# A two-graph GNN block on 8 cores: order of the first loads, five more warm-up transposes, work moved from VectorE to GpSimd and ScalarE

## The chip, the cores and the metric

One Trainium2 chip (trn2), all 8 NeuronCores, one launch. Each core computes 2 of the 16 graphs and holds all the weights; the cores don't talk to each other. The metric is the device time in microseconds of the slowest core, median over the runs. Cores 0 to 3 are one die, 4 to 7 the other.

## The reference

Per graph: 512 nodes, 256 features, `adj` 512x512 with few nonzero entries. Two layers, each with a residual and a layer norm:

```python
# layer 0
Xw = X @ Wv + bv;  sj = Xw @ aw[:d, 0];  si = Xw @ aw[d:, 0]
e = leaky_relu(sj[:, None, :] + si[:, :, None] + ab[0], 0.2)
alpha = A * exp(e);  T = alpha / (alpha.sum(-1) + 1e-12)
H = X @ Wk[0] + (T @ X) @ Wk[1] + (T @ T @ X) @ Wk[2] + biases
x1 = layernorm(x + relu(H))
# layer 1: H = (adj != 0), degrees from adj's first row, edge counts from H
conv(x, W, b) = D^-1 H B^-1 H^T (x @ W^T) + b
h = layer_norm(relu(conv(x1, W1, b1)), gamma, beta)
out = layernorm(x1 + conv(h, W2, b2) + x1)
```

## The kernel before, in words

Everything is float32. A product is made of three TensorE products, because each operand is split into a high part (rounded to the fast float32 format, "hi") and the rest ("lo"): hi·hi, hi·lo, lo·hi. So for each tile ScalarE makes hi (`copy`, L561) and then VectorE makes lo = value - hi (`lo_of`, L790); with 0/1 incidence matrices two products do. Each engine has one instruction list, written out by hand at the end of its block, over helpers that take a graph g (0 or 1) and a block of 128 nodes. Engines wait for each other by semaphores; an instruction that waits holds up all behind it on its engine.

TensorE's list: `keep_warm(8)`, eight transposes of the identity into a bank nobody reads; `begin_banks`, four products of K = 64 rows with the biases; `project_first` in three parts, graph 0's x times two pieces of Wk (rows 0-127, columns 0-255, then 256-511) and then rows 128-255, each part waiting for its weight piece (`wb_hi_done`, `wb_lo_done`); the score columns; `project_y2` and `project_xw`; `degrees(g)`, 16 products with 2 columns each; `hop_one`, then `hop_two` (32 and 16 triples of 256 columns per graph); `edges_of_x(g)`, which for block c waits for x1's hi and lo; `nodes_of_m`, `hidden`, `transpose_h`, `hidden_out`; `edges_of_hw`, `nodes_of_m2`. Matmuls are recorded at L267 (`product`), the warm-up at L284, `begin_banks` at L297, transposes at L279.

Loads: SyncE's queue issues, in this order, `bk`, Wk piece 0, `ab` broadcast to 128 partitions (4 bytes each), `aw`, `bv`, the three other Wk pieces, Wv, Wk[2], graph 1's x^T, four halves of adj^T, x, b1, b2. ScalarE's queue issues graph 0's x^T in three parts. adj itself is loaded over adj^T in `adj_in` once all alphas, `inc_t` and `w_col` of that graph are made.

VectorE between the hops and the edge products (L876 to L961), per graph and block: `first_hop` (rowsum, reciprocal, v), `v_part_lo`, `second_hop` (reads the bank of `hop_two`), `residual`, `statistics`, `mean`, `add_eps`, `x1_out`, `x1_part_lo`; beside them `degree_inverses` (four small instructions, each waiting for the one before) and `incidence`. GpSimd makes the rstd by a power (`inverse_root`, L1261), `double_x1`, and most of hw's lo parts (`hw_part_lo`, L1249).

The end: `nodes_of_m2` fills a bank per block; VectorE's `y_out` (L1023) scales it by dn and adds 2·x1 + b2, `statistics(2)`, `mean`, `add_eps`; GpSimd the root; ScalarE (or, for the last block, VectorE, L1036) the result; SyncE stores.

Of the kernel before, what the change touches and what calls it, by code (L numbers as in the profile page):

```python
# [6 lines left out]
P = 128  # L7
# [13 lines left out]
def gnn_resnorm(nc, x, xt, adj, adjt, wvt, bv, aw, ab, Wk, bk, w1t, b1, gamma, beta, W2, b2, out):  # L21
# [8 lines left out]
    with ExitStack() as ctx:  # L30
# [45 lines left out]
        deg, dn = sb2("deg", [P, 3, NB]), sb2("dn", [P, NB])  # L76
# [33 lines left out]
        def ut_block(ap, d, c):  # L110
# [31 lines left out]
        vcols_done, score_ps, wa_hi_done, wa_lo_done = (  # L142
            sem(n) for n in ("vcols_done", "score_ps", "wa_hi_done", "wa_lo_done"))
# [5 lines left out]
        y2_ps, xw_ps, si_ps, hop1_ps, hop2_ps, m_ps, ut_ps, z_ps, ht_ps, hw_ps, m2_ps, y_ps = (  # L149
            sem2(n) for n in ("y2_ps", "xw_ps", "si_ps", "hop1_ps", "hop2_ps", "m_ps", "ut_ps",  # L150
# [14 lines left out]
        inc_done, inc_t_done, w_steps, dn_steps, be_steps = (  # L165
            sem2(n) for n in ("inc_done", "inc_t_done", "w_steps", "dn_steps", "be_steps"))
# [6 lines left out]
        last_done = sem("last_done")  # L173
# [12 lines left out]
        V_FIRST, DN_STEPS = 3, 5  # L186
# [5 lines left out]
        def _(sp):  # L192
# [11 lines left out]
            def small_loads():  # L204
                sp.dma_start(ab_col[:, :], across(ab)).then_inc(vec_loaded, DMA)
# [12 lines left out]
            def load_adj(g):  # L218
                sp.wait_ge(alpha_done[g], NB)
                sp.wait_ge(inc_t_done[g], NB)  # L220
                sp.wait_ge(w_steps[g], 2)
# [42 lines left out]
        def _(pe):  # L264
# [21 lines left out]
            def vector_columns():  # L286
                pe.wait_ge(vec_loaded, 3 * DMA)
                nc.tensor.transpose(bank_vec, vec[:, :], ident[0:3 * DB, 0:3 * DB]).then_inc(score_ps, 1)
# [64 lines left out]
            def transpose_si(g):  # L353
# [5 lines left out]
                last.then_inc(si_ps[g], 1)  # L359
# [5 lines left out]
            def degrees(g):  # L365
# [6 lines left out]
                pe.wait_ge(w_steps[g], 2)  # L372
                for r in range(NB):
                    last = product(bank_deg[g][:, r, :], [(at(inc_t[g], e, r), w_col[g][:, e, :]) for e in range(NB)])
                last.then_inc(dn_steps[g], 1)
# [20 lines left out]
            def hop_two(g, *blocks):  # L396
                pe.wait_ge(v_done[g], V_FIRST + NB - 1)
                for r in blocks:
                    if r == NB - 1 - (g == 0):
                        pe.wait_ge(dn_steps[g], 2)  # L400
# [104 lines left out]
            keep_warm(8)  # L505
# [17 lines left out]
            hop_two(1, 0)  # L523
            degrees(1)
            hop_two(1, 1, 2, 3)
# [10 lines left out]
            transpose_h(1, 0)  # L536
            hidden(1, 1, 2)
            hidden(0, 3)
            hidden(1, 3)
            transpose_h(0, 2)  # L540
            hidden_out(0, 0)
            hidden_out(1, 0)
            transpose_h(1, 1)
            hidden_out(0, 1)
            transpose_h(1, 2)
            transpose_h(0, 3)
            transpose_h(1, 3)
# [787 lines left out]
```

## Time and profile before

| | us |
|---|---|
| median of 3 runs (128.41 to 134.57) | 129.09 |
| the profiled execution | 129.62 |
| its spans, cores 0 to 7 | 126.4, 126.5, 127.0, 127.1, 127.8, 125.3, 127.4, 127.5 |
| TensorE busy on core 4 | 114.6 (90%) |
| VectorE busy | 92.5 (72%) |
| ScalarE busy | 61.5 (48%) |
| GpSimd busy | 21.9 (17%) |

The span runs from a core's first instruction to its last. The profiled execution took 129.62 us, 1.8 us more than the longest span (core 4). Unless a row says otherwise, rows are of core 4.

### The profile page before, as it was taken

Reading aid. Unit: us, or ns where it says so; the run is one execution under the profiler, and the core shown is the slowest. Engines: PE = TensorE matmul, PEld = TensorE weight load, DVE = VectorE, ACT = ScalarE, POOL = GpSimd, SP = SyncE. Lnnn points to the kernel's source line nnn. Section 1 sums busy time; section 2 is a strip of 40 time slices with the busy share of each in tenths; the row PEclk is TensorE's granted clock in tenths of the full one; section 3 lists DMA queues with packets and bytes.
Section 4 is the critical chain, followed back from the end, with each engine's and each line's share of the span. In section 5 each row is a group of like instructions: output and inputs, shape, how many; then the busy total and the mean of one; then the engine's idle time right before and its main releaser. Section 6 shows DMA issues by size and latency. Waiting matters only on the chain.

```text
span 127.8 us, 2819 instructions; the slowest of 8 cores (125.3 to 127.8 us)
## 1 busy us (share of the span) xinstructions
PE 114.6 (90%) x779; PEld 103.8 (81%) x779; DVE 92.5 (72%) x264; ACT 61.5 (48%) x127; POOL 21.9 (17%) x31
## 2 busy tenths in 40 slices
PE   4795999899999999999499999999999999999900
PEld 4485887867799999999399877888899998999900
DVE  0505217489797789979988899768799953639981
ACT  2504166899998404001325777253348334440361
POOL 3000000000000000022220000000845979000340
PEclk9999999999999999999999999999999999999995
DMA  2699999200562006910000000000000000000036
GB/s 58 162 284 261 300 331 331 47 3 0 193 221 84 0 0 198 406 60 0 0 0 0 8 0 0 0 0 8 0 0 0 8 0 0 0 5 0 0 121 210
DMA packets 7440, 10.54 MB, mean 82 GB/s; under 512 B 633, under 2 KB 4098, under 8 KB 7426
## 3 DMA queue, kind: packets, MB, share of 16 engines
q1 hardware_dynamic: 6994, 9.84, 24.3%
q10 hardware_dynamic: 432, 0.52, 1.7%
q8 instruction: 7, 0.11, 0.4%
q14 instruction: 7, 0.06, 0.2%
HBM read 9.31 MB, written 1.05 MB: 81 GB/s over the span
## 4 chain that ended last, share of the span: by engine, by line
PE 74%; DVE 7%; issue 7%; DMA 6%; ACT 2%; SPq 1%; POOLq 0%; DVEq 0%; POOL 0%; ACTq 0%
PE banks L267 68%; DMA xw<-L_gnn_Wk 6%; PE banks L279 3%; ACT two_hi L561 1%; DVE mean_var L940 1%; DVE stats L945 1%; PE banks L291 1%; DVE xw L1023 1%; PE banks L357 1%; DVE two_lo L1016 1%; DVE x L956 1%; DVE xw L935 1%; POOLq L30 0%; POOL rstd L1261 0%; ACT wb_hi L561 0%
## 5 line engine op out<-in xcount | busy, mean ns | idle before, releaser
L1261 POOL TENSOR_TENSOR rstd<-var,minus_half 128x2 f32<-128x2 f32 (+1 forms) x13 | 8.9, 686 | 100.6 <-DVE var L950 99.5
L561 ACT ACTIVATE one_hi<-xw 128x256 fp32r<-128x256 f32 x16 | 6.4, 418 | 12.1 <-DVE xw L918 6.4
L561 ACT ACTIVATE two_hi<-x 128x256 fp32r<-128x256 f32 x8 | 3.3, 419 | 14.8 <-DVE x L956 14.8
L267 PE MATMUL banks<-wb_hi,one_hi 128*128 128x512 f32 (+1 forms) x20 | 9.0, 448 | 1.6 <-ACT wb_hi L561 1.6
L267 PE MATMUL banks<-two_hi,inc 128*128 128x258 f32 x32 | 7.9, 288 | 1.8 <-DVE two_lo L790 1.8
L267 PE MATMUL banks<-w_hi,big_hi 128*128 128x256 f32 x32 | 9.2, 288 | 0.0
L267 PE MATMUL banks<-one_hi,big_hi 128*128 128x256 f32 x32 | 9.1, 285 | 0.0
L267 PE MATMUL banks<-two_hi,big_hi 128*128 128x258 f32 x32 | 9.1, 285 | 0.0
L267 PE MATMUL banks<-one_hi,big_lo 128*128 128x256 f32 x32 | 9.0, 283 | 0.0
L267 PE MATMUL banks<-one_lo,big_hi 128*128 128x256 f32 x32 | 9.0, 283 | 0.0
L267 PE MATMUL banks<-two_hi,big_lo 128*128 128x258 f32 x32 | 9.0, 281 | 0.0
L267 PE MATMUL banks<-two_lo,big_hi 128*128 128x256 f32 x32 | 9.0, 281 | 0.0
L267 PE MATMUL banks<-w_lo,big_hi 128*128 128x256 f32 x32 | 8.9, 277 | 0.0
L267 PE MATMUL banks<-w_hi,big_lo 128*128 128x256 f32 x32 | 8.8, 276 | 0.0
L267 PE MATMUL banks<-wb_lo,one_hi 128*128 128x512 f32 (+1 forms) x20 | 8.8, 441 | 0.0
L670 ACT ACTIVATE attn<-attn 128x512 f32<-128x512 f32 x8 | 4.9, 628 | 8.0 <-DVE attn L993 7.9
L267 PE MATMUL banks<-wb_hi,one_lo 128*128 128x512 f32 (+1 forms) x20 | 8.1, 404 | 0.0
L267 PE MATMUL banks<-one_hi,inc 128*128 128x256 f32 x32 | 7.9, 288 | 0.2 <-ACT one_hi L561 0.2
L267 PE MATMUL banks<-one_lo,inc 128*128 128x256 f32 x32 | 7.7, 281 | 0.0
L267 PEld LDWEIGHTS banks<-two_hi,inc 128*128 128x128 f32 x32 | 6.0, 189 | 2.2 <-issue 2.1
L267 PE MATMUL banks<-two_hi,inc_t 128*128 128x256 f32 x32 | 7.7, 283 | 0.0
L267 PE MATMUL banks<-two_lo,inc_t 128*128 128x256 f32 x32 | 7.6, 279 | 0.0
(141 smaller groups left out, 379.7 us busy)
## 6 DMA issues: line engine op xcount, KB each, us to landing
adj_in<-adjt SPq DMA_DIRECT2D x4, 512.0 KB, 10.4
adj_in<-adj SPq DMA_DIRECT2D x2, 1024.0 KB, 5.8
x_in<-x SPq DMA_DIRECT2D x2, 512.0 KB, 12.1
out<-xw SPq DMA_DIRECT2D x3, 256.0 KB, 2.5
xw<-L_gnn_Wk SPq DMA_DIRECT2D x4, 128.0 KB, 5.6
attn<-xt SPq DMA_DIRECT2D x2, 256.0 KB, 6.9
attn<-L_gnn_W SPq DMA_DIRECT2D x1, 512.0 KB, 3.7
adj_in<-L_gnn_W SPq DMA_DIRECT2D x1, 512.0 KB, 7.0
```

The costliest lines, as they stand in the source:

```text
L267: last = nc.tensor.matmul(to, left, right, start=(start and t == 0), stop=(stop and t == len(terms) - 1))
L279: last = nc.tensor.transpose(to[:, t * P:(t + 1) * P], block_in, ident[:, :])
L291: nc.tensor.matmul(bank_xw[r][:, D:2 * D], bk_ones[:, :], bk_split[:, D:2 * D], start=False, stop=False)
L357: last = nc.tensor.transpose(bank_si[:, r * P:(r + 1) * P], si_col[g][:, r:r + 1].to_broadcast([P, P]), ident[:, :])
L561: nc.scalar.activation(dst, src, ACT.Copy, scale=scale).then_inc(signal, 1)
L670: nc.scalar.activation(h[g][:, c, :], h[g][:, c, :], ACT.Relu).then_inc(h_done[g], 1)
L935: nc.vector.scalar_tensor_tensor(xw[g][:, r, D:2 * D], xw[g][:, r, D:2 * D], 0.0, x_in[g][:, r, :], ALU.max, ALU.add).then_inc(res_done[g], 1)
L940: nc.vector.bn_aggr(mean_var[n][g][:, r, :], stats[n][g][:, r, :]).then_inc(ln_steps[n][g], 1)
L945: nc.vector.bn_stats(stats[n][g][:, r, :], src).then_inc(ln_steps[n][g], 1)
L956: nc.vector.tensor_scalar(x1[g][:, r, :], xw[g][:, r, D:2 * D], mean_var[0][g][:, r, 0:1], rstd[0][g][:, r:r + 1], ALU.subtract, ALU.mult) ...
L1016: nc.vector.scalar_tensor_tensor(m2_lo[g][:, e, :], bank[g][e][:, 0:D], be[g][:, e:e + 1], f32(m2_hi[g][:, e, 0:D]), ALU.mult, ALU.subtrac ...
L1261: nc.gpsimd.tensor_tensor(rstd[n][g][:, b], var[n][g][:, b], minus_half[:, b], ALU.pow).then_inc(rstd_done[n][g], 1)
```

## The change: what it does

- SyncE: `ab` goes behind graph 1's x^T (and is waited for with it), `aw` and `bv` behind the last Wk piece.
- TensorE: `keep_warm(13)`; `degrees(1)` one block later in graph 1's second hop; another order of `hidden`, `transpose_h` and `hidden_out`.
- ScalarE: x's hi parts ahead of the Wk pieces'; another order of the attention steps; `w1_part_hi` between graph 0's x1 parts; new `y_scaled` for graph 0.
- VectorE: `v_part_lo(1, ...)` and `y_out(0, ...)` are gone; only the first of the four degree instructions stays in the hop stage, the other three run once for both graphs later; incidences and hops in another order.
- GpSimd: `v_part_lo(1, ...)` at the head of its list, `y_sum(0, ...)` behind hw's lo parts.

```diff
             load_wb(0, 0)
-            small_loads()
             load_wb(0, 1)
             load_wb(1, 0)
             load_wb(1, 1)
+            load_vectors()
             sp.dma_start(wvt_raw, ...)
             sp.dma_start(wa_raw, ...)
             load_next_xt()
+            sp.dma_start(ab_col[:, :], across(ab)).then_inc(xt_loaded[1][0], DMA)
...
-            keep_warm(8)
+            keep_warm(13)
...
-            hop_two(1, 0)
+            hop_two(1, 0, 1)
             degrees(1)
-            hop_two(1, 1, 2, 3)
+            hop_two(1, 2, 3)
...
-            hidden(0, 0, 1)
+            hidden(0, 0, 1, 2)
+            transpose_h(0, 0)
             hidden(1, 0)
-            transpose_h(0, 0)
-            hidden(0, 2)
+            hidden(0, 3)
+            hidden(1, 1)
+            transpose_h(1, 0)
+            hidden_out(0, 0)
...
@@ scalar @@
+            def y_scaled(g, c):
+                act.wait_ge(dn_steps, DN_STEPS)
+                act.wait_ge(y_ps[g], c + 1)
+                copy(y[g][:, c, :], bank[g][c][:, 0:D], y_scaled_done, scale=dn[:, g, c:c + 1])
...
+            x_hi(0)
             wb_part_hi(0)
-            x_hi(0)
             x_hi(1)
+            x_hi(2)
             wb_part_hi(1)
-            x_hi(2)
             wb_part_hi(2)
...
@@ vector @@
-            def degree_inverses(g):
+            def degree_sums(g):
                 dve.wait_ge(hop1_ps[g], NB)
+                dve.wait_ge(deg_steps[g], 3)
+                nc.vector.tensor_reduce(deg[:, 0, g, :], bank_deg[g], AXIS.X, ALU.add).then_inc(deg_steps[g], 1)
+
+            def degree_inverses():
...
```

VectorE's list from `first_hop(1)` to the last x1 lo part, after (sh = `second_hop`, res = `residual`, st = `statistics(0, ...)`, lo = `x1_part_lo`, inc = `incidence`, deg = `degree_sums`, each with graph and block; `add_eps(0, g, pair)`):

```
first_hop(1) sh00 deg(0) res00 sh01 st00 res01 sh02 st01 mean00 inc03 sh03 mean01 res02
add_eps00 res03 st02 sh10 mean02 st03 x1_out00 res10 x1_out01 sh11 lo00 mean03 inc10 res11
add_eps01 deg(1) st10 st11 mean10 sh12 mean11 lo01 res12 add_eps10 x1_out02 sh13 st12 res13
x1_out03 x1_out10 mean12 lo02 st13 x1_out11 mean13 lo03 add_eps11 lo10 inc11 x1_out12 lo11
x1_out13 inc12 lo12 lo13
```

The end of VectorE's and GpSimd's lists:

```diff
@@ vector @@
-            y_out(0, 0)
...
             shift(0, 1)
             statistics(2, 1, 2)
+            mean(2, 1, 2)
+            add_eps(2, 1, 1)
+            shift(1, 0)
             y_out(1, 3)
-            mean(2, 1, 2)
-            shift(1, 0)
-            add_eps(2, 1, 1)
             statistics(2, 1, 3)
             mean(2, 1, 3)
+            shift(1, 1)
             add_eps(2, 1, 2)
-            shift(1, 1)
             result(1, 3)
@@ gpsimd @@
+            def v_part_lo(g, *blocks):
+                for r in blocks:
+                    pool.wait_ge(v_hi_done[g], r + 1)
+                    lo_of(v_lo[g][:, r, :], xw[g][:, r, 0:D], v_hi[g][:, r, :], v_lo_done[g])
+
+            def y_sum(g, c):
+                pool.wait_ge(y_scaled_done, c + 1)
+                pool.wait_ge(x1_b2_done[g], 2)
+                nc.gpsimd.tensor_tensor(y[g][:, c, :], y[g][:, c, :], x1_b2[g][:, c, :], ALU.add
+                                        ).then_inc(y_done[g], 1)
+
             identity()
+            v_part_lo(1, 0, 1, 2, 3)
             inverse_root(0, 0, 0)
...
+            y_sum(0, 0)
...
             inverse_root(2, 0, 0)
```

## Rows read from the trace of the kernel before

**Rows 1.** The page of core 4: the chain that ended last, by line.

```profile
PE banks L267 68%; DMA xw<-L_gnn_Wk 6%; PE banks L279 3%; ACT two_hi L561 1%; DVE mean_var L940 1%; DVE stats L945 1%; PE banks L291 1%; DVE xw L1023 1%; PE banks L357 1%; DVE two_lo L1016 1%; DVE x L956 1%; DVE xw L935 1%; POOLq L30 0%; POOL rstd L1261 0%; ACT wb_hi L561 0%
```

**Rows 2.** Spans and mean granted clock of two cores.

```profile
core 3: 127.1 us, clock 0.974
...
core 6: 127.4 us, clock 0.966
```

**Rows 3.** Timeline, TensorE of core 4, first 16 us: start, length, what.

```profile
1.91 1.94 PE L284 MATMUL banks<-ident 128*128 128x128 f32 x8 [1.91 <-POOL ident L1254]
4.57 2.04 PE L297 MATMUL banks<-bk_split,bk_ones 64*128 64x512 f32 x4 [0.72 <-DVE bk_split L790]
...
8.84 0.41 PE L267 MATMUL banks<-wb_lo,one_hi 128*128 128x256 f32 x1
9.05 0.41 PE L267 MATMUL banks<-wb_hi,one_lo 128*128 128x256 f32 x1
11.04 0.55 PE L267 MATMUL banks<-wb_hi,one_hi 128*128 128x256 f32 x1 [1.57 <-ACT wb_hi L561]
...
15.30 0.42 PE L267 MATMUL banks<-wb_hi,one_lo 128*128 128x512 f32 x1
```

**Rows 4.** The same of core 3 (first row) and core 6 (the others).

```profile
4.02 0.76 PE L297 MATMUL banks<-bk_split,bk_ones 64*128 64x512 f32 x1 [0.18 <-DVE bk_split L790]
...
3.78 1.64 PE L297 MATMUL banks<-bk_split,bk_ones 64*128 64x512 f32 x3
...
9.54 0.29 PE L267 MATMUL banks<-wb_hi,one_lo 128*128 128x256 f32 x1
...
14.73 0.36 PE L267 MATMUL banks<-wa_hi,one_hi 128*128 128x258 f32 x1 [0.78 <-DVE wa_lo L790]
```

**Rows 5.** Timeline, the load queue of SyncE, and ScalarE, core 4.

```profile
1.88 0.42 SPq L205 DMA_DIRECT2D ab_col<-L_gnn_ab  x1
...
3.02 1.30 SPq L201 DMA_DIRECT2D xw<-L_gnn_Wk  x3
...
10.37 0.42 ACT L561 ACTIVATE wb_hi<-xw 128x256 fp32r<-128x256 f32 x1 [4.66 <-DMA xw<-L_gnn_Wk]
```

**Rows 6.** Timeline, TensorE of core 4, edge products of both graphs.

```profile
60.83 0.28 PE L267 MATMUL banks<-two_hi,inc 128*128 128x258 f32 x1
...
63.74 0.36 PE L267 MATMUL banks<-two_hi,inc 128*128 128x258 f32 x1 [1.80 <-DVE two_lo L790]
...
70.77 0.40 PE L267 MATMUL banks<-inc_t,one_hi 128*128 128x512 f32 x1
```

**Rows 7.** Stretches of core 0: length, busy (count) PE, PEld, DVE, ACT, POOL; clock; DMA.

```profile
61.00:64.00 3.00, 3.00 (x16) 3.00 (x16) 2.68 (x11) 0.97 (x3) 0.73 (x1) 0.50 0.00 0
64.00:67.00 3.00, 3.00 (x26) 3.00 (x26) 2.56 (x9) 1.82 (x6) 0.00 (x0) 0.93 0.03 5
```

**Rows 8.** Timeline, VectorE of core 4, from v's lo parts to x1's.

```profile
50.02 0.41 DVE L790 TENSOR_TENSOR one_lo<-xw,one_hi 128x256 fp32r<-128x256 f32 x1
50.35 0.87 DVE L928 SCALAR_TENSOR_TENSOR xw<-banks,rowinv,xw 128x256 f32<-128x256 f32 x2
...
56.68 0.17 DVE L883 TENSOR_REDUCE deg<-banks 128x4 f32<-128x8 f32 x1 [0.42 <-PE banks L267]
...
64.22 0.42 DVE L790 TENSOR_TENSOR two_lo<-x,two_hi 128x256 fp32r<-128x256 f32 x1
...
69.12 0.42 DVE L790 TENSOR_TENSOR two_lo<-x,two_hi 128x256 fp32r<-128x256 f32 x1
```

**Rows 9.** GpSimd's group of lo parts of 128x256.

```profile
L1249 POOL TENSOR_TENSOR one_lo<-xw,one_hi 128x256 fp32r<-128x256 f32 x7 | 5.1, 746 | 1.0 <-ACT one_hi L561 1.0
```

**Rows 10.** Timeline, the last y and what follows it, core 4.

```profile
121.16 0.28 PE L267 MATMUL banks<-two_lo,inc_t 128*128 128x256 f32 x1
...
122.33 0.47 DVE L1023 SCALAR_TENSOR_TENSOR xw<-banks,dn,x_b 128x256 f32<-128x256 f32 x1
...
124.89 0.41 DVE L1036 TENSOR_SCALAR xw<-xw,mean_var,rstd 128x256 f32<-128x256 f32 x1 [0.44 <-POOL rstd L1261]
```

More of the change, by code:

```diff
@@ L358, in transpose_si @@
                                                ident[:, :])
-                last.then_inc(si_ps[g], 1)
+                last.then_inc(si_ps, 1)
             def paired(outs, ins):
@@ L1050, in _ @@
             next_x_lo(1)
[L1051 removed]
+            y2_part_lo(0, 0, 1, 2)
+            incidence_t(0, 0)
+            y2_part_lo(0, 3)
             score_parts(0)
             next_x_lo(0)
[L1054 to L1055 removed]
             y2_part_lo(1, 0, 1)
[L1057 removed]
             incidence_t(1, 0)
             incidence_t(0, 1)
+            alphas(0, 0)
             y2_part_lo(1, 2)
@@ L1062, in _ @@
             y2_part_lo(1, 3)
+            incidence_t(1, 1)
             incidence_t(0, 2)
+            weight_column(1)
+            incidence_t(1, 2)
+            alpha_lo(0, 0)
+            incidence_t(1, 3)
             alphas(0, 1)
-            alpha_lo(0, 0)
+            incidence_t(0, 3)
+            weight_column(0)
             alphas(0, 2)
             alphas(0, 3)
-            incidence_t(0, 3)
-            incidence_t(1, 1)
+            alphas(1, 0)
             alpha_lo(0, 1)
-            weight_column(1)
+            alphas(1, 1)
             alpha_lo(0, 2)
-            alphas(1, 0)
-            alphas(1, 1)
+            alphas(1, 2)
             alpha_lo(0, 3)
             alpha_lo(1, 0, 1)
-            alphas(1, 2)
             incidence(0, 0)
-            incidence_t(1, 2)
-            incidence(0, 1)
+            alpha_lo(1, 2)
             alphas(1, 3)
-            alpha_lo(1, 2)
-            incidence(0, 2)
             first_hop(0)
             alpha_lo(1, 3)
-            v_part_lo(0, 0)
-            incidence(0, 3)
-            v_part_lo(0, 1, 2)
-            incidence_t(1, 3)
-            degree_inverses(0)
-            v_part_lo(0, 3)
-            first_hop(1)
-            v_part_lo(1, 0)
-            second_hop(0, 0)
-            second_hop(0, 1)
-            residual(0, 0)
-            v_part_lo(1, 1)
-            residual(0, 1)
-            statistics(0, 0, 0)
-            v_part_lo(1, 2)
-            statistics(0, 0, 1)
-            second_hop(0, 2)
-            mean(0, 0, 0)
-            v_part_lo(1, 3)
+            v_part_lo(0, 0, 1, 2)
+            incidence(0, 1)
+            v_part_lo(0, 3)
+            incidence(0, 2)
+            first_hop(1)
+            second_hop(0, 0)
+            degree_sums(0)
+            residual(0, 0)
+            second_hop(0, 1)
+            statistics(0, 0, 0)
+            residual(0, 1)
+            second_hop(0, 2)
+            statistics(0, 0, 1)
+            mean(0, 0, 0)
+            incidence(0, 3)
+            second_hop(0, 3)
             mean(0, 0, 1)
-            second_hop(0, 3)
             residual(0, 2)
@@ L1109, in _ @@
             residual(0, 3)
+            statistics(0, 0, 2)
             second_hop(1, 0)
-            statistics(0, 0, 2)
+            mean(0, 0, 2)
+            statistics(0, 0, 3)
+            x1_out(0, 0)
             residual(1, 0)
-            degree_inverses(1)
-            mean(0, 0, 2)
-            x1_out(0, 0)
-            statistics(0, 0, 3)
+            x1_out(0, 1)
             second_hop(1, 1)
+            x1_part_lo(0, 0)
             mean(0, 0, 3)
-            x1_part_lo(0, 0)
+            incidence(1, 0)
+            residual(1, 1)
             add_eps(0, 0, 1)
-            residual(1, 1)
+            degree_sums(1)
             statistics(0, 1, 0)
-            second_hop(1, 2)
             statistics(0, 1, 1)
             mean(0, 1, 0)
+            second_hop(1, 2)
+            mean(0, 1, 1)
+            x1_part_lo(0, 1)
             residual(1, 2)
-            mean(0, 1, 1)
-            x1_out(0, 1)
             add_eps(0, 1, 0)
@@ L1219, in _ @@
             statistics(2, 0, 2)
-            y_out(0, 3)
             mean(2, 0, 2)
+            y_out(1, 0)
             statistics(2, 0, 3)
-            y_out(1, 0)
+            y_out(1, 1)
+            shift(0, 0)
             mean(2, 0, 3)
+            statistics(2, 1, 0)
             add_eps(2, 0, 1)
-            shift(0, 0)
-            y_out(1, 1)
-            statistics(2, 1, 0)
             statistics(2, 1, 1)
```

245 lines of the change are left out of this document (121 added, 124 removed).

## The prediction

> **What bounds the kernel now.** I read the chain that ended last first: 68% of core 4's span is TensorE's `product` line, and no line of another engine has over 1%; beside it only a Wk load has 6% [rows 1]. With TensorE busy 90% of the span, the time is its matmuls plus three leaks, which I then looked for in TensorE's timeline on every core: the start, one wait in the middle, and the end behind the last matmul.
>
> The start: on core 4, 256-column products follow each other every 0.21 us (8.84 to 9.05), which is TensorE's 1.2 GHz level; then TensorE waits 1.57 us for the hi part of a Wk piece, and the last slow product stands at 15.3 [rows 3]. At 2.4 GHz the pitch is 0.12 us, for 26 products start in a 3 us stretch [rows 7]. Core 6 is at the fast pitch by 9.54 [rows 4]. The other cores get there between 9.4 and 11.5.
>
> The middle: the edge products begin at 60.83 and wait 1.80 us for x1's lo part of block 1, made by VectorE; the next stage starts at 70.77, 9.9 us for 64 products that need 64 x 0.12 = 7.7 [rows 6]. After the wait, core 0 shows a granted clock of 0.50 and 16 products in 3 us, where the next 3 us have 26: ten products, 1.2 us, lost on top [rows 7]. The same fall follows on six cores of eight; not on cores 4 and 6. The stage takes 11.1 to 11.2 us on those six.
>
> The end: the last y product starts at 121.16, its y is scaled at 122.33, and the last result starts at 124.89 [rows 10].
>
> **Start: loads and warm-up.** Without `ab`, `aw` and `bv` ahead of it, the second Wk piece is issued at 1.88 instead of 3.02, 1.1 us earlier, and 128 four-byte packets don't run before it [rows 5]. On core 4 it landed only at 10.3, 4.66 us after ScalarE began to wait for it [rows 5]; on the others it came before TensorE wanted it, by hi parts at 7.0 to 8.4, so there it gains nothing. On core 4 I take 2.5 us: TensorE reached graph 1's y2 products at 23.3 there, at 20.8 on core 7, the next slowest.
>
> Five more transposes cost (1.94 - 0.42)/7 = 0.22 us each [rows 3], 1.1 us, and `begin_banks` queues behind them. On core 6 it began at 3.78, straight behind the eight: now 4.9. On core 3 it began at 4.02, so 0.9 is lost [rows 4]; on core 4, from 4.57, 0.3; on core 7 (5.10) nothing. Does the clock rise earlier for it? Core 6 is the test: its TensorE worked without a gap from 1.91 and was still slow until about 9.5, no sooner than cores that had waited up to 0.9 us for the bias [rows 4]. From below, then, the transposes bring nothing and cost 1.1; from above, the clock would be up when the projection starts, and the 21 or so slow products save 0.09 us each, 2.0. I take the lower end, as the row of core 6 is the nearest.
>
> The Trainium skill has a rule on this, in "TensorE: Matmul & The Clock Gate", Part 4: transposes don't count as work in the way that brings the full clock. Core 6's trace agrees. By the opposite rule the 2.0 us would come.
>
> ScalarE's new order puts x's third part before Wk's second piece; by the page's median that part lands about 8.1, two conversions of 0.5 end at 9.1, and the projection wants it at 4.9 + 2.0 + 12 x 0.21 = 9.5: nothing, with 0.4 us to spare. The earlier Wk[2] takes away the 0.78 us that core 6 waits for it [rows 4].
>
> **Attention.** The high parts of graph 0's alphas 1 to 3 move behind graph 1's scores. Counted from graph 1's si transposes at 30.1 on core 4 with ScalarE's own pitches (0.61 a score, 0.52 an exp or hi part), alpha 1's lo part is ready at 35.9 and wanted at 37.5, and the last xw at 41.5 for 42.8. The smallest margin is about 1 us: cost nothing, and if it is wrong up to 1 us a block.
>
> **Middle: VectorE's chain to x1.** VectorE is full from 50.02 on, so I count its list between v's lo part at 50.02 and the end of x1's lo part of block 2 at 64.22 + 0.34 [rows 8]. A 256-wide step takes 0.33 us (50.02 to 50.35). Gone: four lo parts of v, 1.3; graph 1's degree step, which began at 56.68 after 0.42 idle and occupied 0.9, of which 0.1 stays, 1.3 with the idle [rows 8]; one statistics that now comes later, 0.33. Added: two incidences, 0.67, and two sums, 0.2. Net -2.1. But being earlier, VectorE now waits for the second hop's banks: its work before `second_hop(0, 3)` ends at about 53.1 and the bank is ready at 53.55, and later 0.2 for block (1, 2). So lo part 2 is ready at 64.56 - 2.1 + 0.65 = 63.1 to 63.4. TensorE wants it at 60.83 + 2 x 0.95 = 62.7; lo part 1 comes at 60.5 and is wanted at 61.8. The wait of 1.80 becomes some 0.7. Graph 1's last lo part (old 69.12) comes at 67.6 and isn't waited for. The stage ends at 60.83 + 7.7 + 0.8 = 69.3 instead of 70.77: 1.5 us, and 2.7 where the clock fell: a wait of 0.78 on core 6 left the pitch fast [rows 4], so I expect no fall after 0.7. Bounds: 0 if the wait stays, 3.5 if wait and fall both go.
>
> GpSimd takes v's lo parts at 0.75 us each [rows 9] against VectorE's 0.34. v's last hi part is ready at 50.6, so they run from 49.4 to 52.4, and TensorE wants the last at 54.4: hidden, with 2 us of cover. What queues behind them is only the first rstd, wanted after 54.5.
>
> **Layer 1.** TensorE has no wait over 0.2 us from 64 to 113; a new order can't shorten it. w1's hi part goes into idle time of ScalarE. The three late degree steps (0.8) and w1's lo part (1.1) delay u's lo part, by my count to 78.3 for a first use at 78.1 and a second at 78.8. I take 0, bound 0.5.
>
> **End.** Graph 0's y goes over ScalarE (0.48) and GpSimd (0.75), so VectorE loses 4 x 0.40 = 1.6 us of work. But the last y is behind a chain: statistics of block 2, then its mean (0.5 later), epsilon (0.3), and a shift, which waits for a GpSimd root. Those stood behind `y_out(1, 3)` and now stand ahead of it. I get `y_out(1, 3)` at 123.0 where it was 122.33; 0.2 comes back after it, since the three steps are no longer between: +0.4. From below, if the work taken off counts whole and y starts as its bank is ready (121.5), -0.8; from above +0.8.
>
> **The sum** is made for each core's own span. Core 3: 127.1 + 0.9 - 2.7 + 0.4 = 125.7. Core 6: 127.4 + 1.1 - 0.8 - 1.5 + 0.4 = 126.6 [rows 2]. Core 7: 127.5 + 0 - 2.7 + 0.4 = 125.2. Core 4: 127.8 - 2.5 - 1.5 + 0.4 = 124.2. The slowest by the mean of the first two is 126.1 (core 6 also had a clock fall in its first hop, which any core may have again), 1.7 below core 4's 127.8; with 1.8 around the span 127.9. The profiled execution lies 0.5 above the median of the runs, but part of that is core 4's late load, which goes: from the median 129.09 I take off 1.9 and say **127.2 us**.
>
> **Rivals.** (a) The transposes do wake the clock: the projection runs at full pitch, up to 2.0 less: 125.3. For it: nothing in core 6. (b) My VectorE count is pessimistic: the middle wait vanishes (0.8) and the end gains 0.8 instead of losing 0.4: 127.2 - 2.0 = 125.2. (c) VectorE and GpSimd hold each other up where both read two tiles of SBUF: two residuals of graph 0 fall beside GpSimd's four lo parts, each waits up to 0.75; the middle wait is back near 1.5 to 1.8 and the clock falls after it: 127.2 + 0.8 + 1.2 = 129.2. No row shows the two kinds beside each other; GpSimd's 0.75 is the same beside VectorE's products from PSUM. (d) The other side: the later projection. If the 1.1 us later start makes a core's clock rise at its next occasion only, a further slow stretch as long as core 0's (the 3 us row at 0.50 and a little on both sides [rows 7]) costs about 1.7. On core 6: 126.6 + 1.7 = 128.3, plus 1.8: 130.1. It decides once the projection starts after about 6.9 on a core that used to rise early. (e) The change doesn't bring the load forward: the piece waits for bytes in flight, not for its issue. One core keeps its late start: 127.8 - 1.5 + 0.4 + 1.8 = 128.5.
>
> The Trainium skill states such a lock in "SBUF — State Buffer", section "Who interferes with whom": a VectorE instruction with two SBUF inputs and a GpSimd instruction that reads SBUF exclude each other. By it (c) is what would happen; no row here shows it.
>
> **Chances.** Forecast 0.50; (a) 0.11, (b) 0.13, (c) 0.13, (d) 0.08, (e) 0.05. The range 125.3 to 129.1 holds the forecast, (e) and about half of (a), (b) and (c); it leaves out some 0.2: the other halves and (d). Faster by over 2% means under 126.5, slower over 131.7; 2% is about what a measurement of this kernel tells from no change. Faster: (a), (b) nearly whole and a sixth of the forecast, 0.31. Slower: a quarter of (d), 0.03. Within: 0.66.
>
> **What would show it.** Right: no core's Wk wait over 0.3 us; `begin_banks` at 4.9 or later on all; fast pitch no sooner than 9.4; the middle wait 0.3 to 1.1 us with no clock of 0.50 behind it; `y_out(1, 3)` 1.5 to 2 us behind the last product. Wrong: fast pitch at 7 (a); no middle wait and 8 us for the edge products (b); VectorE's residuals or GpSimd's lo parts longer than 0.75 (c); a core still slow at 13 (d).

## The result and the profile after

The changed kernel takes **126.92 us** (median of 4 runs, 126.75 to 127.02); against before the ratio is 0.9857, 95% interval 0.9809 to 0.9905. Here and below some runs are disturbed on one die (up to 134.57 for the kernel before); the ratios leave them out, the medians don't. The profiled execution took 127.02 us, 125.5 of it the span of its slowest core. So the time came out 0.3 us below the forecast of 127.2, a gain of 1.4%, less than the 2% that a measurement of this kernel surely tells from no change. It did not come out the way it was worked out: at the start, the middle and the end a step missed, and the misses nearly cancelled. That the total fits is luck.

The page of the profile after, core 2: busy row and clock row.

```profile
PE 114.8 (91%) x784; PEld 104.3 (83%) x784; DVE 89.4 (71%) x253; ACT 63.1 (50%) x131; POOL 28.0 (22%) x39
...
PEclk9999999999999999999999999999999999999965
```

No slice of the clock row is low until the end: the fall in the middle [rows 7] is gone, on all eight cores (none takes over 9.4 us from edge to node products). Spans and mean clock by core, after:

```profile
core 2: 125.5 us, clock 0.980
core 3: 125.4 us, clock 0.980
core 4: 124.8 us, clock 0.988
...
core 6: 124.4 us, clock 0.987
core 7: 124.9 us, clock 0.993
```

Forecast for these: core 3 125.7, core 6 126.6, core 7 125.2, core 4 124.2. Only core 6 is far off. Of the 3.0 us by which it ended earlier than before, 1.5 is the fall of the clock in its first hop, which the prediction kept in its span and which this profile doesn't have. A table of the stages, each the median over the eight cores of the distance between two starts in TensorE's timeline, us:

| stage | before | after |
|---|---|---|
| span's start to first hop | 33.06 | 32.75 |
| first hop's start to second hop's | 11.50 (core 6: 13.0) | 11.50, all cores |
| second hop to edge products | 13.29 | 13.64 |
| edge products to node products | 11.23 | 9.21 |
| node products to edge products of hw | 35.03 | 35.50 |
| edge products of hw to last product | 15.37 | 15.12 |
| last product to span's end | 7.47 | 7.23 |

Core 0 after at the start, TensorE:

```profile
1.90 3.00 PE L286 MATMUL banks<-ident 128*128 128x128 f32 x13 [1.90 <-POOL ident L1262]
4.84 1.27 PE L299 MATMUL banks<-bk_split,bk_ones 64*128 64x512 f32 x4
...
7.21 0.28 PE L269 MATMUL banks<-wb_hi,one_hi 128*128 128x256 f32 x1
7.33 0.28 PE L269 MATMUL banks<-wb_lo,one_hi 128*128 128x256 f32 x1
...
8.93 0.35 PE L269 MATMUL banks<-wb_hi,one_hi 128*128 128x256 f32 x1 [1.20 <-ACT wb_hi L563]
```

And core 2:

```profile
4.84 2.07 PE L299 MATMUL banks<-bk_split,bk_ones 64*128 64x512 f32 x4
6.84 0.58 PE L269 MATMUL banks<-wb_hi,one_hi 128*128 128x256 f32 x1
...
10.85 0.41 PE L269 MATMUL banks<-wb_hi,one_hi 128*128 128x256 f32 x1
11.06 0.36 PE L269 MATMUL banks<-wb_lo,one_hi 128*128 128x256 f32 x1
```

`begin_banks` starts at 4.84 on every core, as forecast. But core 0 does its four products in 1.27 us instead of 2.07 and projects at a pitch of 0.12, the 2.4 GHz level; cores 1, 4 and 6 project at that pitch too. Core 2 is at 0.21 until 11.06, like cores 3, 5 and 7 (until 10.2 to 11.1). What core 0 wins it hands to a wait of 1.20 us for Wk's second piece. ScalarE on core 0 shows why:

```profile
7.75 0.63 ACT L563 ACTIVATE one_hi<-attn 128x512 fp32r<-128x512 f32 x1 [2.80 <-DMA attn<-xt]
8.28 1.14 ACT L563 ACTIVATE wb_hi<-xw 128x256 fp32r<-128x256 f32 x2
```

The Wk piece stands behind x's third part, which lands at 7.7. The middle, core 2, VectorE and then GpSimd:

```profile
47.50 0.16 DVE L894 TENSOR_REDUCE deg<-banks 128x4 f32<-128x8 f32 x1
47.70 0.68 DVE L950 SCALAR_TENSOR_TENSOR xw<-xw,x_in 128x256 f32<-128x256 f32 x1
...
49.03 0.92 DVE L950 SCALAR_TENSOR_TENSOR xw<-xw,x_in 128x256 f32<-128x256 f32 x1
...
51.51 0.39 DVE L950 SCALAR_TENSOR_TENSOR xw<-xw,x_in 128x256 f32<-128x256 f32 x1
...
57.13 0.48 DVE L943 SCALAR_TENSOR_TENSOR xw<-banks,rowinv,xw 128x256 f32<-128x256 f32 x1 [0.38 <-PE banks L269]
...
65.68 0.43 DVE L888 TENSOR_SCALAR inc<-adj_in 128x512 fp32r<-128x512 f32 x1
```

```profile
46.68 2.99 POOL L1257 TENSOR_TENSOR one_lo<-xw,one_hi 128x256 fp32r<-128x256 f32 x4 [44.45 <-ACT one_hi L563]
```

Two residuals that run beside GpSimd's lo parts take 0.68 and 0.92 us, the next one 0.39; on all eight cores the figures are 0.68 or 0.69 and 0.92 or 0.93. GpSimd is held up once as well: of its four lo parts three take 0.73 and the third, which starts at 48.06 beside the first of these residuals, 0.92.

```profile
L1257 POOL TENSOR_TENSOR one_lo<-xw,one_hi x4: 727/734/919, 46.7 to 48.9; 128x256 fp32r<-128x256 f32 x4
```

TensorE of core 2 in the same stretch:

```profile
47.39 0.28 PE L269 MATMUL banks<-one_hi,big_lo 128*128 128x256 f32 x1
47.80 0.36 PE L269 MATMUL banks<-one_hi,big_hi 128*128 128x256 f32 x1
...
61.00 0.36 PE L269 MATMUL banks<-two_hi,inc 128*128 128x258 f32 x1 [0.64 <-DVE two_lo L802]
...
66.07 0.76 PE L269 MATMUL banks<-two_lo,inc 128*128 128x256 f32 x2
66.67 0.28 PE L269 MATMUL banks<-two_hi,inc 128*128 128x258 f32 x1
...
89.55 0.63 PE L281 MATMUL banks<-ident,attn 128*128 128x128 f32 x4 [0.28 <-ACT attn L672]
```

Where before has a wait of 1.80 for x1's block 1 [rows 6] there is one of 0.64, for block 2. Three smaller gaps are new: 0.30 beyond the pitch at 47.80, behind the degree sum of 47.50; nearly 0.4 before 66.67, behind the incidence block of 65.68; 0.28 at 89.55, for ScalarE's relu. The end, VectorE's last y and last result of core 2, whose last product starts at 118.12:

```profile
120.04 0.48 DVE L1038 SCALAR_TENSOR_TENSOR xw<-banks,dn,x_b 128x256 f32<-128x256 f32 x1
...
122.41 0.41 DVE L1051 TENSOR_SCALAR xw<-xw,mean_var,rstd 128x256 f32<-128x256 f32 x1 [0.81 <-POOL rstd L1269]
```

The last y starts 1.92 us behind the last product (before: 1.17, [rows 10]), the last result 4.29 behind it (3.73).

### The profile page after: what moved, and what is told of

Same layout as the page of the kernel before. It is cut to its first block, busy times and chain, and to the rows that moved or that the text cites. A ratio compares the mean times of both kernels' runs of the same rounds, so it can differ in the third digit from the quotient of the medians.

```text
span 125.5 us, 2837 instructions; the slowest of 8 cores (123.9 to 125.5 us)
## 1 busy us (share of the span) xinstructions
PE 114.8 (91%) x784; PEld 104.3 (83%) x784; DVE 89.4 (71%) x253; ACT 63.1 (50%) x131; POOL 28.0 (22%) x39
## 4 chain that ended last, share of the span: by engine, by line
PE 73%; DVE 12%; issue 8%; ACT 2%; POOL 2%; DVEq 1%; POOLq 1%; ACTq 0%
PE banks L269 64%; PE banks L281 2%; PE banks L286 2%; DVE stats L960 2%; DVE attn L1008 2%; PE banks L299 2%; DVE two_lo L802 1%; DVE mean_var L955 1%; DVE xw L933 1%; PE banks L293 1%; ACT big_hi L563 1%; PE banks L359 1%; DVE xw L943 1%; DVE xw L1038 1%; POOL xw L1294 1%
## 5 line engine op out<-in xcount | busy, mean ns | idle before, releaser
L1257 POOL TENSOR_TENSOR one_lo<-xw,one_hi 128x256 fp32r<-128x256 f32 x11 | 8.0, 751 | 45.6 <-ACT one_hi L563 45.6
L802 DVE TENSOR_TENSOR two_lo<-banks,two_hi 128x256 fp32r<-128x256 f32 (+1 forms) x12 | 6.0, 510 | 3.5 <-ACT two_hi L563 3.5
L269 PE MATMUL banks<-wb_hi,one_hi 128*128 128x512 f32 (+1 forms) x20 | 8.3, 415 | 0.0
L269 PE MATMUL banks<-wb_lo,one_hi 128*128 128x512 f32 (+1 forms) x20 | 8.3, 413 | 0.0
L269 PE MATMUL banks<-two_lo,inc 128*128 128x256 f32 x32 | 7.9, 285 | 0.1
## 6 DMA issues: line engine op xcount, KB each, us to landing
xw<-L_gnn_Wk SPq DMA_DIRECT2D x4, 128.0 KB, 4.7
```

The costliest lines, as they stand in the source:

```text
L269: last = nc.tensor.matmul(to, left, right, start=(start and t == 0), stop=(stop and t == len(terms) - 1))
L802: nc.vector.tensor_tensor(dst, src, f32(hi), ALU.subtract).then_inc(signal, 1)
L1257: nc.gpsimd.tensor_tensor(dst, src, f32(hi), ALU.subtract).then_inc(signal, 1)
```

## The experiments

Theories: that five more transposes only delay (as forecast), or that they bring the clock; that the middle gain is VectorE's order; that GpSimd's lo parts relieve VectorE, or block it. Below, y2 stands for the first of graph 0's y2 products. Ratios are against before, on the same chip; medians of the runs about the start stand in the table at the end. e9 to e11 ran on another chip than the other experiments.

**e1, 8 transposes in the kernel after**

```diff
-            keep_warm(13)
+            keep_warm(8)
```

> The kernel after with 8 warm-up transposes instead of 13; nothing else. Theory T (the five further transposes brought the full clock early on cores 0, 1, 4 and 6, where the projection began at the 0.12 us pitch at 6.0 to 6.4 us): begin_banks starts at 3.8 to 5.1 us again, no core has the fast pitch before 9 us, and the cores that then run slow reach y2 at 13.8 to 14.5. The slowest core stays within 0.5 us of now, 126.4 to 127.4, since the slowest cores of the kernel after were slow until 11 us in any case. Rival N (transposes count for nothing and half of the cores rose early by chance): again some cores at the fast pitch by 6.5 us, and 1.0 us faster on every core, 125.9 us.

Ratio 1.0147 [1.0034, 1.026]: both theories missed the time. No core was fast before its projection (all begin it 2.0 us or more behind the start of `begin_banks`), so N is out. Five cores reach y2 at 13.6 to 14.5. The three others reach it at 16.0, 16.4 and 18.4, and they are the three that waited over 0.4 us for Wk's second piece while still slow. Core 6:

```profile
9.56 0.55 PE L269 MATMUL banks<-wb_hi,one_hi 128*128 128x256 f32 x1 [0.68 <-ACT wb_hi L563]
...
21.60 0.41 PE L269 MATMUL banks<-wa_hi,one_hi 128*128 128x258 f32 x1
21.82 0.31 PE L269 MATMUL banks<-wa_lo,one_hi 128*128 128x258 f32 x1
```

After a wait at 9.6 it stays at the slow pitch until 21.8. Core 4 of before (late wait at 11.04, slow until 15.3 [rows 3]) is a case with a longer wait and a shorter slow stretch. It isn't a rule with a clear edge: core 2 of e1 waited 0.38 and was fast at 10.0, and core 4 of e8 waited 0.55 at 10.33 while slow and was fast at 11.24. Every one of the four runs of e1 has a core with a span of 128.0 us or more; in the first four runs of the kernel after the longest is 125.5.

**e2, 20 transposes** (`keep_warm(20)`)

> The kernel after with 20 warm-up transposes instead of 13. Theory T (work on TensorE without a gap from 1.9 us brings the clock up, transposes too): begin_banks starts at 5.6 to 6.4 us and every core has the fast pitch before its first projection product or a few behind it; y2 starts at 14.0 to 14.6 on all cores, the slowest core gains 0.3 to 0.8 us: 126.1 to 126.6. Rival N (they count for nothing): begin_banks starts 1.5 us later on all cores, half of them stay slow until 11 us or later, and the time is 128.0 to 128.5.

Ratio 0.9957 [0.9853, 1.0062]. All eight cores are fast by their first projection product. On core 3 the clock rose among the transposes, with nothing else on TensorE yet; core 4's 20 took the full 4.50:

```profile
1.90 3.74 PE L286 MATMUL banks<-ident 128*128 128x128 f32 x20 [1.90 <-POOL ident L1262]
5.57 1.19 PE L299 MATMUL banks<-bk_split,bk_ones 64*128 64x512 f32 x4
```

```profile
1.91 4.50 PE L286 MATMUL banks<-ident 128*128 128x128 f32 x20 [1.91 <-POOL ident L1262]
6.34 1.19 PE L299 MATMUL banks<-bk_split,bk_ones 64*128 64x512 f32 x4
```

Theory T holds for the clock. The gain forecast from it doesn't come: core 0 waits 1.17 us for Wk and falls back (clock 0.50 from 12 us on, y2 at 17.5), and on cores 2, 3 and 5 the clock falls in the first hop, which takes 13.0 instead of 11.5. That second fall stands in eight of the sixteen profiles, with 8, 13 and 20 transposes, on one to three cores; what brings it stays open.

Over all profiles, the projection has the fast pitch from its first or second product on, on none of 24 cores with 8 transposes (before, e1, e12), on 44 of 88 with 13 (2 to 7 of the eight in one profile), and on 15 of 16 with 20.

**e3, 13 transposes in the kernel before** (the same edit the other way)

> The kernel before with 13 warm-up transposes instead of 8; nothing else of the change. Theory T: some cores, about half, have the fast pitch when their projection begins, but wait for the second Wk piece, which is still issued at 3.0 us; the time of the slowest core is within 1 us of before, from 128 to 129.5. Prediction's view (they cost 1.1 us and bring nothing): every core's projection starts at 6.8 us, the fast pitch comes no sooner than 9.4 us, and the time is 129.3 to 130.2.

Ratio 1.002 [0.9953, 1.0087], median 129.1. Cores 1 to 4 begin the projection at 6.2 to 6.6, at the fast pitch or one product before it; three of these wait 0.22, 1.42 and 2.09 us for Wk. Theory T again; without the earlier weights no gain in time can be told.

**e4, Wk's second piece converted ahead of x's third part**

```diff
+            wb_part_hi(1)
             x_hi(2)
-            wb_part_hi(1)
```
(the same with `x_lo(2)` and `wb_part_lo(1)`)

> The kernel after with the second Wk piece converted ahead of x's third part again, on ScalarE and VectorE; nothing else. The cores that rise early wait 0.5 to 1.2 us at product 13 for this piece's hi part, which stands behind x's third part (that one lands at 7.4 to 7.7 us). Theory O (the order on ScalarE makes them wait): the wait at product 13 goes (the piece was issued at 1.9 us and takes about 4.5), the early cores wait at the last third instead, 0.3 us or less, and are 0.5 to 0.8 us earlier at y2; the slow cores are unchanged, so the slowest core and the time stay within 0.3 us. Rival L (the piece itself lands at 8 us): no change on any core.

Ratio 0.9874 [0.9755, 0.9992]. No core waits at product 13. The conversion starts at 6.4 to 7.9 instead of 7.5 to 8.3, and the two early cores reach y2 at 12.8 and 13.2, earlier than any core of after (13.6). Theory O. Only core 4 keeps that lead: core 3, which waited just 0.22 us at 10.47, falls to a clock of 0.50 from 14 to 16 us and begins its first hop at 32.78, like cores that rose late. My forecast had called this order free, from a slow-clock count.

**e5, degree sum and incidence blocks earlier**

```diff
+            degree_sums(0)
             second_hop(0, 0)
-            degree_sums(0)
...
             incidence(1, 1)
+            incidence(1, 2)
             x1_out(1, 2)
             x1_part_lo(1, 1)
             x1_out(1, 3)
-            incidence(1, 2)
+            incidence(1, 3)
             x1_part_lo(1, 2, 3)
             edge_inverses(0)
-            incidence(1, 3)
```

> The kernel after with graph 0's degree sum ahead of VectorE's first second_hop step, and graph 1's last two incidence blocks earlier (the one into VectorE's idle time behind block 1, the other ahead of the last lo parts of x1). Theory P (two places in VectorE's new list hold TensorE: 0.30 us in graph 0's second hop, for the degree bank, and 0.4 us in graph 1's edge products, for the last incidence block): both gaps go, the second hop starts to end 0.3 us sooner, the edges stage takes 8.9 us instead of 9.2, and the time falls by 0.4 to 0.7 us. Rival (the gap in the second hop is something else, and the last lo parts of x1 become late): gaps stay, no change, or 0.3 slower.

Half right. Second hop to edge products 13.28 instead of 13.64, so the 0.36 was the degree sum. Edge products to node products stay at 9.18: the gap of 0.38 goes, but block 1 of graph 1 now waits 0.34 for its lo part, a gap 0.34 longer. The ratio, 0.9918 [0.9872, 0.9964], doesn't resolve 0.4 us.

**e6, graph 1's lo parts of v on VectorE again**

```diff
             first_hop(1)
+            v_part_lo(1, 0)
             second_hop(0, 0)
             degree_sums(0)
             residual(0, 0)
+            v_part_lo(1, 1)
...
+            v_part_lo(1, 2)
...
+            v_part_lo(1, 3)
             incidence(0, 3)
...
             identity()
-            v_part_lo(1, 0, 1, 2, 3)
```

> The kernel after with graph 1's four lo parts of v made by VectorE again, at about the places that they had before; the rest of VectorE's list stays as it is after. Theory D (GpSimd's lo parts took 1.35 us off VectorE but held its first two residuals up, 0.69 and 0.93 us where the next take 0.40, so the net relief was 0.55): both residuals take 0.40 us, x1's lo part of block 2 is ready 0.5 us later and the middle wait grows from 0.64 to 1.1 to 1.3 us; the time is 0.5 us longer. The prediction's count without a hold-up: wait 2.0 us (1.35 more) and a fall of the clock behind it on some cores, time 1.3 to 2.5 us longer.

Both expectations of the wait fall: it is 0.64 on every core, as after. The residuals are back to 0.42:

```profile
46.94 0.42 DVE L950 SCALAR_TENSOR_TENSOR xw<-xw,x_in 128x256 f32<-128x256 f32 x1
...
48.35 0.41 DVE L950 SCALAR_TENSOR_TENSOR xw<-xw,x_in 128x256 f32<-128x256 f32 x1
```

So the blocking is real (0.8 us of VectorE), and so is the work taken off (1.35), but in the new order neither reaches the middle wait. In the kernel after VectorE stands idle for 0.38 before 57.13, waiting for TensorE's bank; the load ahead of that moment only fills the idle time, and the wait of 0.64 is made by the steps behind it. In e6 the idle time is gone, but the same step starts as long ahead of the edge products as after (1.16 us). What the move costs is the second hop: to the edge products it takes 13.98 instead of 13.64, as the first lo part now stands ahead of the degree sum. Ratio 0.9986 [0.9923, 1.005], some 1% above after. Besides the 0.34 there is 0.3 more at the start of the hidden stage and 0.34 at the end, where GpSimd takes graph 0's third y up 0.3 late; the cause of these I did not find.

**e7, layer 1's old order** (the calls from `hidden(0, 0, ...)` to the last hw block on all four engines, as before)

> The kernel after with the order of layer 1 as it was before, on TensorE, ScalarE, VectorE and GpSimd, from the first hidden block to the last hw block. Theory H (the new order put a transpose behind a relu that isn't ready, 0.28 us of wait at 89.5 and 0.2 at 91.5, and costs up to 0.8 us): the stage takes 26.3 us instead of 27.1, with no wait before the transposes, and the time is 0.4 to 0.8 us shorter. Rival (the stage is longer for the late degree step or w1's lo part, which stay): the stage stays at 26.8 to 27.1 and the time within 0.3 us.

Ratio 0.9902 [0.9847, 0.9958]. The rival: the stage is 27.12. TensorE, then VectorE of core 1:

```profile
77.94 0.40 PE L269 MATMUL banks<-wb_hi,two_lo 128*128 128x512 f32 x1
78.64 0.47 PE L269 MATMUL banks<-wb_hi,two_hi 128*128 128x512 f32 x1 [0.30 <-issue]
```

```profile
67.20 0.16 DVE L909 TENSOR_SCALAR be_count<-banks 128x4 f32<-128x4 f32 x1 [0.45 <-PE banks L269]
...
73.81 0.16 DVE L900 TENSOR_SCALAR deg<-deg 128x8 f32<-128x8 f32 x1
...
74.39 0.17 DVE L904 SCALAR_TENSOR_TENSOR dn<-deg 128x8 f32<-128x8 f32 x1
...
76.89 1.28 DVE L802 TENSOR_TENSOR w_lo<-banks,w_hi 128x512 fp32r<-128x512 f32 x2
```

VectorE of the kernel before, core 7:

```profile
69.89 0.16 DVE L894 TENSOR_SCALAR be_count<-banks 128x4 f32<-128x4 f32 x1 [1.60 <-PE banks L267]
...
78.91 1.27 DVE L790 TENSOR_TENSOR w_lo<-banks,w_hi 128x512 fp32r<-128x512 f32 x2
```

The wait is in another place: `hidden(1, 0)` waits for w2's lo part, which ends at 78.17. In both kernels VectorE's list of this stage starts with `be_count`, released by TensorE 0.27 us behind the first node product. From there to the end of w2's lo part it takes 10.29 us before and 10.97 here, and the three common degree steps (73.81 to 74.49) are the 0.68 between. In the new order the loss shows at other places (89.55 above). It is no lead from the middle that is given back: in e10 the three cores that lose theirs to the clock take the same 35.5 us from node products to edge products of hw. Core 7 of this run shows what an early clock risks (columns: PE busy with count, PEld, DVE, ACT, POOL, granted clock, DMA share, GB/s):

```profile
8.00:10.00 2.00, 0.18 (x1) 0.19 (x1) 0.63 (x2) 0.94 (x2) 0.00 (x0) 1.00 1.01 273
10.00:12.00 2.00, 1.64 (x12) 1.49 (x11) 1.08 (x3) 0.63 (x1) 0.00 (x0) 0.96 0.59 201
12.00:14.00 2.00, 2.00 (x8) 1.47 (x7) 0.86 (x2) 0.63 (x1) 0.00 (x0) 0.50 0.68 223
...
22.00:24.00 2.00, 2.00 (x12) 1.50 (x10) 1.46 (x6) 1.51 (x4) 0.00 (x0) 0.98 1.02 291
```

TensorE was idle for nearly 2 us at 8 to 10, waiting for Wk, and the clock was at 0.50 from 12 to 22: span 129.7, 4 to 5 us over its neighbours.

**e8, the old end** (`y_scaled` and `y_sum` out, `y_out(0, ...)` and VectorE's old order back)

> The kernel after with graph 0's y scaled and added by VectorE alone again, and VectorE's list at the end as before. The prediction's count: the end behind the last product is 0.4 us shorter than after, as the chain of the statistics stands behind the last y again. What the trace of after suggests instead (7.20 us behind the last product where it was 7.48): 0.3 us longer than after, with the last y some 0.5 us later behind the last product. Time within 0.4 us either way.

Ratio 0.9935 [0.9876, 0.9994]. The last y is 1.17 behind the last product, the last result 3.73, against 1.91 and 4.28 after. Last product to span's end is 6.64 (median), against 6.79 to 6.89 in e1, e2, e4, e7, e9 and e14, which have the new end: 0.2 shorter, the sign of my count. But e5 and the first profile of after, with the new end too, have 7.32 and 7.23; from the last result to the end the kernel after takes 2.95 in one profile and 2.57 in the other, so the difference can't be told.

**e9, the old order of loads** (`ab`, `aw`, `bv` ahead of Wk's second piece)

> The kernel after with ab, aw and bv loaded ahead of the second Wk piece again, which is then issued at 3.0 us instead of 1.9; nothing else. Theory E (the earlier issue brings the piece forward by 1.1 us on every core): the cores that have the full clock at 6.5 us wait 1.5 to 2.5 us for the piece where they waited 0.5 to 1.2, the late cores up to 1 us, and the slowest core is 0.5 to 1.5 us later. Rival (the piece waits for bytes in flight, not for its issue): waits as after, 0.2 to 1.2 us on half of the cores, and the time within 0.3 us of it.

Ratio 1.0163 [1.0085, 1.024]: Theory E, more than its upper end. Cores 0 and 4 wait 1.78 us, core 4's clock then falls to 0.50 from 12 to 20 us (y2 at 17.2, span 129.2). On the seven others, spans are 123.6 to 125.5, as after. In each of the four runs one core takes 129.2 to 131.0 us at a mean clock of 0.95.

**e10, VectorE's old middle** (its old list from the first hop to the edge products, `hop_two(1, 0)` ahead of `degrees(1)`, no GpSimd lo parts)

> The kernel after with VectorE's list from the first hop to the edge products as it was before (with v's lo parts of both graphs), without GpSimd's lo parts, and graph 1's degree products after one block of its second hop; degree sums stay single steps and two incidence blocks of graph 0 stand behind the first hop. Theory M (the middle is worth what the stages show, 12 products' pitch lost and a wait of 1.80 against 0.64): from the second hop to the node products 24.0 to 24.6 us instead of 22.85, the wait back at 1.2 to 1.9 us and a fall of the clock behind it on several cores; the time 1.3 to 2.2 us longer than after. Rival (the middle wait is set by TensorE's own second hop and two steps behind it, so that it stays near 0.7 here too): the stages within 0.5 us and no fall.

Ratio 0.9947 [0.9903, 0.999], median 128.61. The wait is 1.66 on every core, and on cores 3, 6 and 7 the clock falls behind it; these take 11.1 us from edge to node products, the other five 9.8 to 10.0. Core 7:

```profile
60.64 0.36 PE L269 MATMUL banks<-two_hi,inc 128*128 128x258 f32 x1 [1.66 <-DVE two_lo L802]
```

```profile
60.00:62.00 2.00, 1.36 (x10) 1.35 (x11) 2.00 (x9) 0.88 (x3) 0.00 (x0) 1.00 0.00 0
62.00:64.00 2.00, 2.00 (x12) 2.00 (x11) 1.68 (x7) 0.42 (x1) 0.73 (x1) 0.51 0.00 0
```

Theory M: the order is worth 1.0 us of this wait and, on some cores, 1.2 of clock. In time the wait alone brings little, as the new order pays for it with the degree sum and the incidence block: from second hop to node products the five cores take 23.1 us and after 22.85; the three take 24.4. In the other profiles with the new middle no core takes over 9.5 us.

**e11, combined**

```diff
+            wb_part_hi(1)
             x_hi(2)
-            wb_part_hi(1)
...
+            degree_sums(0)
             second_hop(0, 0)
-            degree_sums(0)
...
             incidence(1, 1)
+            degree_inverses()
             x1_out(1, 2)
...
             w1_part_lo()
-            degree_inverses()
```
and the end as in e8.

> The kernel after with four changes: the second Wk piece converted ahead of x's third part, graph 0's degree sum ahead of the first second_hop step, the three common degree steps in VectorE's idle time before x1's block (1, 2), and the end as before (graph 0's y by VectorE alone). Theory: no wait over 0.3 us at product 13 except where the piece lands late; 0.35 us from the second hop; up to 0.3 us in the hidden stage (27.1 to 26.8); 0.2 to 0.3 us at the end; the undisturbed cores' spans 0.7 to 1.0 us shorter than after's 124 to 125.5, and the time 126.0 to 126.5. Rival (what is gained is given back at the next wait, as in the edge products of the kernel with the incidence blocks moved): the time stays at 126.7 to 127.1.

Ratio **0.9815** [0.9748, 0.9882], median 126.66 where before had 130.03 on that chip (128.53 at its lowest). The start, the second hop (13.28) and the beginning of the hidden stage (8.10 from the node products instead of 8.41) gain as expected; the hidden stage itself stays at 27.13. Three cores still wait 0.58 to 1.26 us for a Wk piece that lands late. The kernel after wasn't run on this chip, and the intervals overlap (0.9857 [0.9809, 0.9905]), so a gain over it isn't shown.

**e12 and e13, the combined kernel with 8 and with 20 transposes; e14, the kernel after once more**

> The combined kernel with 8 warm-up transposes instead of 13. Theory B (a core whose clock is low and that waits for a Wk piece at about 9 us rises only at a later occasion; the transposes matter because they let the clock rise ahead of that wait): with Wk's second piece converted first that wait is gone on most cores, most rise at 9 to 11.5 us and reach y2 at 13.6 to 14.5, one core in eight or fewer rises late; the time is 126.5 to 128, up to 1.5 us longer than the combined kernel on the same chip. Theory C (8 transposes are too few in themselves): as with 8 transposes before, two or more cores reach y2 after 15.5, and the time is 129.5 to 131.

> The combined kernel with 20 warm-up transposes. All cores have the full clock at 6.7 to 7.9 us. Theory B: no core can rise late, but a core that waits over 1 us for the second Wk piece may fall again, for some 10 us, which costs it 4 to 5 us; if no core waits so long, every core reaches y2 at 13.2 to 14.0 and the time is 125.7 to 126.4. Rival (the transposes' 1.5 us at the start aren't won back): y2 at 14.5 to 15 and the time 0.5 us longer than the combined kernel on the same chip.

> The kernel after itself, for comparison on one chip with the two others of this call: 126.7 to 127.2 us in its fast runs, the middle wait 0.64 on every core, 0.93 us for the second residual beside GpSimd's lo parts; the combined kernel's 126.4 to 126.7 would be 0.3 us below it.

e12: no core waits for Wk's second piece, all reach y2 at 13.1 to 14.4; ratio 0.9834 [0.9669, 0.9998], two of its four runs at 125.54 and 125.92. Its longest spans in the three runs that the ratio rests on are 124.0 to 125.7, where e1 had 128.0 to 130.0 in every run. Theory B: eight transposes do, once no wait meets a slow core. e13: its runs lie between 125.59 and 139.05 and give no ratio; seven cores reach y2 at 13.0 to 15.8 (core 6, the last of them, was still slow behind its twenty), and core 7, which stood idle twice, falls:

```profile
10.79 0.19 PE L290 MATMUL banks<-ident,vec 6*128 6x6 f32 x1 [0.74 <-DMA vec<-L_gnn_bv]
11.87 0.64 PE L269 MATMUL banks<-wb_hi,one_hi 128*128 128x512 f32 x1 [0.88 <-ACT wb_hi L563]
```

e14: ratio 0.9895 [0.9848, 0.9941], 0.4% above the first measurement of the same kernel; this is what a difference between two measurements is worth. Its core 4 waits 1.75 us at 10.0 and does not fall, so a long wait is a risk and no certainty.

| | transposes | Wk piece 2 | median us | ratio |
|---|---|---|---|---|
| after, e14 | 13 | behind x | 126.92, 127.52 | 0.986, 0.990 |
| e1 | 8 | behind x | 131.18 | 1.015 |
| e2 | 20 | behind x | 130.99 | 0.996 |
| e9 | 13 | behind x, issued late | 130.94 | 1.016 |
| e4 | 13 | ahead of x | 127.05 | 0.987 |
| e11 | 13 | ahead of x | 126.66 | 0.982 |
| e12 | 8 | ahead of x | 126.56 | 0.983 |

## Why the prediction was right or wrong

**The transposes: wrong.** This is the step that failed in kind: "the transposes bring nothing and cost 1.1", with core 6 of before as its test. With thirteen in a row half of the cores have the full clock at the start of the projection, after and in e3, with twenty fifteen of sixteen (e2, e13), with eight none. The cost isn't there either: the four cores that stayed slow reach y2 at 14.6 to 14.9, where they had 14.0 to 15.2 before. Rival (a) was the mechanism, its price wasn't: 2.0 us forecast, but the early cores run into the wait for Wk, and the slowest core is one that stayed slow. The Trainium skill's rule in "TensorE: Matmul & The Clock Gate", Part 4, that transposes don't count towards the full clock, is not what e2's core 3 shows; there the clock rose with transposes alone on TensorE, 3.74 us for 20 against 4.50.

**The load: right in kind, too small.** I took 2.5 us on core 4 and nothing elsewhere. Core 4 reached y2 3.7 us sooner, though it also rose early, so not all of this is the load's; e9 shows that without the earlier issue two cores wait 1.78 and one loses its clock. The term left out is the clock that hangs on the wait. ScalarE's order "nothing, with 0.4 us to spare" is wrong at the fast clock: core 0 waits 1.2 us there, cores 6 and 4 0.6 and 0.5, and with the old order none does (e4, on two early cores).

**The middle wait: right, by a wrong account; what it is worth, too high.** Forecast 0.7, measured 0.64, with no fall behind it. But e6 shows that the four lo parts taken off VectorE, 1.3 of my net 2.1, have no part in it in the new order. The order has (e10: 1.66). I had also charged the edge stage 0.8 of waiting; it has 1.5, the rest being the last incidence block and short gaps, and the second hop, for which I had charged nothing, lost 0.36 to the degree sum. So the stages from the second hop to the nodes gained 1.67 us on the six cores where the clock had fallen and I had 2.7, and 0.4 on cores 4 and 6 where I had 1.5. On the six, three quarters of the gain is the clock.

**Rival (c): its mechanism is there, its price not.** VectorE's residuals take 0.3 and 0.5 us longer beside GpSimd, and one of GpSimd's lo parts 0.2. "SBUF — State Buffer", section "Who interferes with whom", of the Trainium skill has such an exclusion, and these rows agree with it; I had 1.5 us for it and found 0.8, all in VectorE's slack.

**Layer 1: forecast 0, bound 0.5, measured +0.47** from node products to edge products of hw. The term was named, the late degree steps, and put at nothing: they are the 0.68 by which w2's lo part is late (e7). With them out of that list the stages take 0.3 less (e11: 35.22); the old order of layer 1 together with them out wasn't run. The products behind, which I hadn't counted, are 0.25 faster, so 0.2 is left.

**The end: the count held, the conclusion didn't.** `y_out(1, 3)` 1.91 behind the last product (forecast 1.5 to 2), the last result 0.55 later than before (forecast 0.4); yet the span ended 0.2 sooner behind the last product, since from the last result to the end it took 2.9 us instead of 3.7. Both figures wander by more than my term between profiles of one kernel.

**Rival (d)** had the right fear at the wrong place: a core that waits before its clock is up can rise late (e1), and one that waits after it may fall (e7, e9, e13). The transposes shorten the time in which the first can happen.

**How the misses cancelled**, on core 3: start +0.9 forecast and -0.2 measured (at the first hop), middle -2.7 and -1.7, the two stages of layer 1 together 0 and +0.2, end +0.4 and 0.0. The sums are -1.4 and -1.6. The last step, from spans 1.7 us shorter to a time 1.9 us shorter, has no row behind its 0.2; the slowest span came to 125.5 instead of 126.1.

## What to carry to other kernels

Ask of a wait at the start not only how long it is but what the clock does behind it: core 6 of e1 waited 0.7 us and reached y2 about 4 us behind its neighbours. Bring the operand that TensorE wants first through every queue first, conversions included, before adding warm-up. And work taken off a full engine is worth only what lies behind the last moment at which that engine itself waits; look for that idle row before counting the load. A sum that comes out right can hide this: compare each term with its own stage.

## What the runs showed of the hardware

- The granted-clock column doesn't show the slow start: core 6 of e1 has 1.00 in every 2 us stretch from 2 to 22 us at a pitch of 0.21 us for 256 columns (1.2 GHz), while after a fall the same pitch reads 0.50 (e7's core 7).
- Transposes alone raised the clock (e2, core 3: 20 in 3.74 us, 4.50 at the slow pitch).
- A wait of 1.2 to 2.1 us at about 9 us was followed by a clock of 0.50 for 8 to 10 us on some cores (e2 core 0, e7 core 7, e9 core 4) and not on others (1.75 us, e14 core 4).
- VectorE's residual, two operands in SBUF, takes 0.68 and 0.92 us beside GpSimd's subtraction and 0.39 to 0.42 alone; one of GpSimd's four took 0.92 instead of 0.73. VectorE's steps from PSUM (0.47) didn't change.
